# First attention: P times V ahead of the maxima in each step of TensorE's loop

**Trace summary.** The page is one execution under the profiler, slowest core; times in us unless marked ns, Lnnn a source line. Parts: engine busy times, 40 slices in busy tenths (PEclk is TensorE's granted clock), DMA queues, the critical chain, the costliest instruction groups (busy, mean ns, idle before and its releaser), DMA issues. The chain is left out here.

```text
span 478.1 us, 7369 instructions; the slowest of 8 cores (468.2 to 478.1 us)
## 1 busy us (share of the span) xinstructions
PE 386.7 (81%) x2958; PEld 181.3 (38%) x2958; DVE 312.9 (65%) x447; ACT 259.0 (54%) x382; POOL 184.7 (39%) x180
## 2 busy tenths in 40 slices
PE   0689379789888989899986698977898898876953
PEld 0356223233322323233343256733454454433422
DVE  4859358877787777770045985975637577498154
ACT  1542136666666667668634325355486775954042
POOL 9046081111201122131301960017757867969010
PEclk9999789999999999999998699999899999988878
DMA  8968700000000000000029104001112232525100
GB/s 158 288 254 108 174 1 1 2 1 1 2 1 0 1 2 1 1 2 1 0 65 329 49 1 179 1 1 56 48 44 89 61 100 78 192 67 180 50 1 23
DMA packets 13958, 31.27 MB, mean 65 GB/s; under 512 B 1539, under 2 KB 3869, under 8 KB 13917
## 3 DMA queue, kind: packets, MB, share of 16 engines
q1 hardware_dynamic: 13923, 30.79, 22.4%
HBM read 29.17 MB, written 1.62 MB: 64 GB/s over the span
## 5 line engine op out<-in xcount | busy, mean ns | idle before, releaser
L473 DVE TENSOR_REDUCE a_mpart<-a_ps 128x2 f32<-128x1024 f32 x96 | 113.5, 1220 | 26.2 <-PE a_ps L587 25.1
L394 ACT ACTIVATE a_p<-a_ps 128x1024 f32<-128x1024 f32 (+1 forms) x104 | 104.6, 1024 | 28.2 <-PE a_ps L614 26.2
L1286 POOL TENSOR_TENSOR a_p<-a_p 128x512 f16<-128x512 f32 (+1 forms) x60 | 73.0, 1244 | 36.9 <-ACT a_p L1371 36.9
L1592 PE MATMUL a_ps<-a_p,a_v 128*97 128x512 f16 (+1 forms) x180 | 52.6, 403 | 18.3 <-POOL a_p L1286 17.9
L628 PE MATMUL a_ps<-a_p,a_v 128*32 128x256 f32 (+1 forms) x832 | 66.2, 391 | 0.7 <-ACT a_p L394 0.7
L1425 DVE TENSOR_REDUCE a_mpart<-a_ps 128x1 f32<-128x512 f32 (+1 forms) x64 | 39.9, 637 | 34.5 <-PE a_ps L1551 34.1
L1580 PE MATMUL a_ps<-a_q,a_k 98*128 98x512 f16 (+1 forms) x180 | 50.1, 388 | 0.8 <-ACT a_q L1351 0.8
L302 POOL TENSOR_SCALAR a_last_in<-a_pair_in 32x401 f32<-32x401 f32 (+1 forms) x12 | 6.3, 525 | 107.4 <-ACT a_pair_in L373 107.3
L1370 ACT ACTIVATE a_p<-a_ps 128x512 f32<-128x512 f32 (+1 forms) x60 | 36.2, 604 | 21.1 <-PE a_ps L1580 20.8
L587 PE MATMUL a_ps<-a_k,a_q 64*128 64x512 f16 (+1 forms) x224 | 33.9, 334 | 14.6 <-ACT a_p L394 11.8
L614 PE MATMUL a_ps<-a_q,a_k 64*128 64x512 f16 (+1 forms) x208 | 40.7, 388 | 1.3 <-DVE a_mpart L473 1.0
(11 more groups left out here) (239 smaller groups left out, 581.1 us busy)
## 6 DMA issues: line engine op xcount, KB each, us to landing
a_k<-in_ctxT SPq DMA_DIRECT2D x4, 800.5 KB, 15.2
f_wq_in<-in_wq SPq DMA_DIRECT2D x4, 768.0 KB, 14.7
a_stage<-in_wo SPq DMA_DIRECT2D x4, 768.0 KB, 5.4
f_raw<-in_Wd SPq DMA_DIRECT2D x4, 688.0 KB, 4.9
f_raw<-in_Wg SPq DMA_DIRECT2D x5, 512.0 KB, 3.3
f_raw<-in_Wu SPq DMA_DIRECT2D x5, 512.0 KB, 3.6
a_k<-a_k_parts SPq DMA_DIRECT2D x6, 200.1 KB, 7.4
a_v<-in_wq SPq DMA_DIRECT2D x1, 1024.0 KB, 20.1
```

What stands on the lines that cost most here:

```text
L394: act.activation(p_buf[0:n, e % NP, :, :], psum[0:n, bank:bank + 2, :], ACT.Exp, scale=float(HD) ** -0.5).then_inc(s_exp, 1)
L473: ins = dve.tensor_reduce(parts[:, :, m], psum[:, bank:bank + 2, 0:ln], AX, ALU.max)
L1286: pool.tensor_tensor(p16[0:n, buf, 1, :], p32[0:n, buf, :], p16[0:n, buf, 0, :], ALU.subtract).then_inc(s_plo, 1)
L1592: ins = pe.matmul(oT[g % 2], v1[0:n, vp, t, g, :], p16[0:n, e % NP, pp, :], start=t == 0 and o == 0, stop=t == T - 1 and o == len(passes) - 1)
```

**Timings so far.**

| | before |
|---|---|
| time, median of 3 runs | 480.23 us (479.56 to 482.08) |
| the profiled execution | 479.93 us, span 478.1 us |
| TensorE matmul busy, whole span | 386.7 us (81%) |
| VectorE busy | 312.9 us (65%) |
| ScalarE busy | 259.0 us (54%) |
| GpSimd busy | 184.7 us (39%) |
| TensorE busy from 80 to 200 us | 17.16 to 18.30 us of each 20 us |
| VectorE busy there | 14.63 to 15.90 us of each 20 us |
| ScalarE busy there | 12.65 to 13.77 us of each 20 us |
| granted TensorE clock there | 1.00 |

**Reference program.**

```python
q = jnp.einsum('bqd,hd->bqh', x, wq).reshape(B, Qlen, N_HEADS, HEAD_DIM)
k = jnp.einsum('bkd,hd->bkh', encoder_hidden_states, wk).reshape(B, Klen, N_KV_HEADS, HEAD_DIM)
v = jnp.einsum('bkd,hd->bkh', encoder_hidden_states, wv).reshape(B, Klen, N_KV_HEADS, HEAD_DIM)
...
scores = jnp.einsum('bhqd,bhkd->bhqk', q, k) / np.sqrt(HEAD_DIM).astype(np.float32)
attn = jax.nn.softmax(scores.astype(jnp.float32), axis=-1).astype(q.dtype)
out = jnp.einsum('bhqk,bhkd->bhqd', attn, v)
```

**Patch.** In a step of the loop TensorE issued the scores of the next step, the maxima of this step, and P times V of the step before. Now P times V comes before the maxima. The other engines' programs are as before, and so are the ring's slots.

```diff
                 if e + 1 < NE:
                     score(e + 1)
+                if e >= LAG:
+                    p_v(e - LAG)
                 for turn in plan[e]:
                     if turn[0] == "M":
                         take_turn(turn)
-                if e >= LAG:
-                    p_v(e - LAG)
                 for turn in plan[e]:
                     if turn[0] == "S":
                         take_turn(turn)
```

**Predicted.** The prediction took TensorE as the loop's busiest engine, with VectorE and ScalarE close behind. A gain of 2.1 us and a loss of 2.6 summed to +0.5 us, about 480.7 us; range 477.5 to 483.5 us.

**Effect.** Run time stayed within half a per cent, down by 0.36%.

The change made the kernel a little faster: the median of 20 runs is 477.81 us, against 479.11 us for the kernel before in 20 runs beside them. The ratio is 0.9964 with a 95% interval of 0.9946 to 0.9981, so 0.9 to 2.6 us off the time.

The account below looks back on a forecast made before the run.

Parts of the forecast that it names:

- The gain: Behind each shift turn: P times V runs inside TensorE's wait, saving about 0.35 us; six steps, -2.1 us.
- the loss: After each output turn: later maxima delay VectorE's reductions, stalling later scores about 0.43 us; six phases, +2.6 us.
- the other side that the prediction allowed: Loop: TensorE recovers most of 11.8 us, slot slack covers later reductions; about 5 us sooner, 475 us; faster: chance 0.24.
- where order does not count: Rest of the loop: held by TensorE's own work, so the order makes no difference there; nothing added to the sum.

**Why the prediction was wrong.**

The forecast was 480.7 us, no change that matters, as the sum of a gain of 2.1 us and a loss of 2.6. The kernel went from 479.11 to 477.81 us (ratio 0.9964, 0.9946 to 0.9981). The time lies in the range given and moved by less than 0.5%, but to the other side. The gain was too small by the phase boundary, which was priced at nothing, and the loss was too large and made of the wrong thing.

**The main cause.** P times V of the step before needs no result of the step that it stands in, so ahead of the maxima it runs while TensorE would wait for ScalarE. In the old order the maxima idled 11.8 us for the exponential from 80 us on: six times 1.43 us behind a shift turn, two times 1.10 us at a phase boundary, and six small ones. In the new order 1.6 us are left, but the scores now wait 8.2 us for VectorE's reductions. Between the second and the eighth shift turn the loop became 1.38 us shorter, and 1.51 us of that lie in the two intervals in which no spare work covers the phase boundary (20.89 us each before, 20.11 and 20.16 after); the four others sum to +0.13 us. In those two the step with the 1.10 us wait fell from 2.38 to 1.13 us. Elsewhere the 0.66 us won behind the shift turn are all but given back: 0.60 us in the very next step, where scores wait for a reduction. So the other side that the prediction allowed, 475 us with most of the 11.8 us recovered, did not come either. With the new order in the one step behind the shift turn alone the loop gained 2.18 us, with it in the two steps around the boundary alone 0.50 us; with every step changed except the one behind the shift turn, 0.46 us.

**The step that failed first: the phase boundary was not priced.** The prediction spoke of most of the waits as lying behind the shift turn, and left out two of 1.10 us. There ScalarE copies the finished output to SBUF and then takes the next exponential; the copy waits for the last P times V of the phase, the maxima wait for that exponential. In the new order both P times V around the copy run earlier, and the two intervals concerned gained 1.05 and 1.00 us from shift to output turn, where I had 0.35. That the copy makes this wait was shown from the other side: with TensorE's old order and ScalarE's copy put behind the exponential, the 1.10 us waits vanished and each such interval fell from 20.89 to 19.94 us.

**The gain behind the shift turn: right in size, by luck in part.** The prediction put 0.35 us on each of six such steps, 2.1 us in all, and counted no more because VectorE would be busy with reductions. With the order changed in that step alone the loop gained 2.18 us, and the wait of 1.43 us fell to 0.86, by the 0.57 us of P times V. But it was 0.44 to 0.46 us in the four intervals with spare work at the phase boundary and 0.20 in the two without, and no scores waited for a reduction: the next maxima waited 0.31 us for the next exponential. So ScalarE, not VectorE, kept the gain below 0.57 us.

**The loss: too large, and only in part of the kind expected.** The prediction expected the maxima's later reduction to stall the scores for 0.43 us behind each output turn, 2.6 us in all. The stall is in that place, at 0.27 to 0.29 us, and makes its step 0.19 to 0.22 us longer; over six phases that is an estimate of 1.2 us. What the way from output turn to shift turn gave back was 1.90 us, and the rest of it is TensorE's own time, which the prediction held to be free of the order ("where order does not count"). A step that is followed by spare work and has no wait takes 2.24 us in the old order and 2.34 in the new one, twice on this way, and the step ahead of the shift turn 1.20 us for 1.00, also without a wait. Against this stand 0.34 us won in five of the six intervals, where the maxima no longer wait for an exponential.

The order as the cause of the 0.10 us is shown twice: where the new order stood in only two steps of a phase, the steps with it that spare work follows took 2.33 to 2.34 us, and those in the old order, in the same trace and without a wait, 2.23 to 2.24. And with the old order kept in all steps followed by spare work, a shift or an output turn, the scores still waited 7.6 us for reductions, but the loop gained 2.24 us and not 1.38, and the way from output turn to shift fell from 11.08 to 10.82 us, against 10.78 before.

A further run, with the old order in the step ahead of the output turn and the two behind it, was 0.28 us worse than the full change; it took the stall away but made the maxima wait for the exponential ahead of the output turn, so it does not price the stall.

**Where the 0.10 us come from.** In the old order the scores and the maxima, both matmuls of 64 rows in pairs, stand side by side; the starts of the two pairs are 0.22 us apart. From such a pair to the next P times V or spare work, over all 128 rows, it is 0.32 us. A step in the old order has one such crossing. In the new order a step has scores, P times V, maxima; if the next scores follow, the maxima pair with them, and the step takes 1.11 to 1.12 us as before. If spare work or a turn comes between, the step has two crossings. The Trainium skill, in "TensorEngine Tiling (Array Packing)", section Key Properties, says that a change of the tiling mode (not of the tile alone) drains TensorE; the 0.10 us agree with that. That it is the drain, and not another cost of leaving the pair, was only argued: no run separates them.

**The gains do not add.** Behind the shift turn the new order was worth 2.18 us alone and 0.92 inside the full change. With the full change the scores behind the shift turn already wait about 0.5 us for a reduction, since the maxima of the steps ahead came later, and VectorE's first reduction there starts 0.15 us later (2.73 instead of 2.58 us behind the shift turn). In three of the four intervals with spare work at the boundary the full change ends level with the kernel before (22.19 to 22.20 us against 22.19 to 22.22). In the last interval the part behind the output turn grew by 0.46 us instead of 0.3: the stall (0.22 us) and the two steps with spare work (0.21) cost the same, but no maxima are computed ahead of its last shift turn any more, so there was no wait for an exponential to win back. The two single changes that gained most, the new order behind the shift turn alone (2.18 us) and the copy put behind the exponential (2.28 us), were not tried together.

**What to carry to other kernels.**

In an in-order engine, ask of each wait what stands behind it that is ready, and move it ahead only in the steps that wait: here one step in thirteen gave 2.18 us, the same move in every step 1.38. List a wait's occurrences one by one before pricing it; a total of 11.8 us hid waits with different makers, and one of them was a copy standing ahead of an exponential in another engine's queue. When an order is changed, count also which neighbours it parts: matmuls over the same rows that no longer stand together cost TensorE 0.10 us in each step that spare work followed, though none of them waited, and nothing in the steps that ran straight on into the next scores.

On the first point the Trainium skill, in "PSUM — Partial Sum Buffer", section Engine vs sequencer instructions, says that matmuls start and complete in program order; the traces here agree, as P times V, whose input had long been ready, began only behind the maxima that waited 1.43 us.

**What the runs showed of the hardware.**

- From the start of a pair of 64-row matmuls to the start of what follows it is 0.22 us where another such pair follows and 0.32 us where matmuls over all 128 rows follow. An order with one more such crossing took 0.10 us more (2.24 us to 2.34 us for the same step with the same instructions), at a granted clock of 1.00. Behind P times V it was 0.57 us to either kind.
- The distances between two marks of the loop repeat to 0.02 us between the cores of one execution at a granted clock of 1.00, where the whole time of most runs of one kernel spreads by 3 to 5 us. A change of 0.2 us in one interval can be read there, though comparing total times would not show it.
